# Two-layer perceiver on one core: next query before the first set of turns, output before the second, V kept as masked halves of head pairs

## The chip, the cores and the metric

The kernel runs on 1 core of one Trainium2 chip, as one launch. The metric is the device time in microseconds (us), the median of several executions; lower is better. The engines are named PE (matrix), PEld (the weight loads of PE), DVE (vector), ACT (scalar), POOL (GpSimd) and SP (which issues DMAs).

## The reference, cut to what matters

`x` has 32 batches of 64 rows of 256 numbers, the context has 32 batches of 256 rows, all in float32. Six steps follow one another, each adding to `x`:

```
x = x + cross0(norm(x), ctx)       # 16 heads of 16, 64 queries on 256 keys
x = x + self0(norm(x))             # groups of 64 rows attend to themselves
x = x + experts0(x)                # best 2 of 8 experts
x = x + cross1(norm(x), ctx, mask) # as cross0, with a pad mask and a source mask
x = x + self1(norm(x))             # causal
x = x + experts1(x)                # each expert takes its best rows
```

An attention layer computes `softmax(q k^T / 4) v` for each head and multiplies the joined heads by an output matrix.

## The kernel before

Rows of `x` are worked on in 16 tiles of 128, that is two batches each. Every layer is written out by hand, once for each engine (`cross_tensor`, `cross_scalar`, `cross_vector`, `cross_gpsimd`, and `self_...`), and each engine works through its own list in the order written. Semaphores tie the lists together; no scheduler changes the order. The tiles of a cross layer run in hardware loops of two tiles. C0, S0, C1, S1 stand below for cross0, self0, cross1, self1.

The 16 heads are taken in 8 pairs of 32 columns. A matmul whose result has 32 rows uses one of four column groups of PE, so four pairs work beside one another. In a cross layer a batch goes through these steps, with the names of the code:

- `transpose_y` (L184), `query` (L191): the normed rows of the next tile are turned and multiplied by the query weights. ACT copies the turned rows out (`yT`, L326) and the query (`query`, L332); POOL spreads it over head pairs (`spread`).
- `key` (L200), `value` (L207): keys and values of the context, the value in two halves `k`.
- `scores` (L221): eight matmuls into the four banks of the PSUM tile `scores`. DVE takes maxima (`maxima`; L439 in C0, L448 and L454 in C1), ACT the exponentials (`exps`, L353).
- `turns` (L235): 16 transposes of the probabilities, again into the banks of `scores`. In C0 a bank is free only when the exponentials of the scores that stand in it are done. DVE copies banks 0 and 1 out (`first_turns`, L465), ACT banks 2 and 3 (`second_turns`, L361). In C1 the maxima write the masked scores to SBUF, so a bank is free after DVE.
- `product` (L248): probabilities times V, 16 matmuls, each with the 32 columns of a head pair as weights and 128 moving columns (64 queries of the even head, 64 of the odd). Half of each result is of no use: even-head rows with odd-head queries and the reverse. L255 then spreads the reciprocals of the row sums. DVE joins the halves with two masks and scales them (`context`: L473, L474, L477).
- `output` (L262): the output weights, for the tile before.

PE always works on two batches in turn: the scores of batch b, then the turns and the product of batch b-1.

The self layers do the same on 64 keys: L700 scores, L709 turns, L722 spread of reciprocals, L731 product (weights of 64 rows and 32 columns, so eight matmuls work beside one another), L907, L908, L910 context.

The trace shows two records for each float32 matmul and its weight load (16 matmuls stand as x32); transposes have one.

Of the kernel before, what the change touches and what calls it, by code (L numbers as in the profile page):

```python
# [17 lines left out]
B = 32  # L18
# [100 lines left out]

CROSS = ["yT_in_psum", "yT_ready", "q_in_psum", "q_ready", "qbd_ready", "k_in_psum", "k_ready", "v_in_psum",  # L120
# [6 lines left out]
def cross_sync(nc, sp, m, L, s, next_to_load=None, more_loads=None):  # L127
# [11 lines left out]
    def next_loads(t, odd):  # L139
        for c in range(BT):  # L140
            b = t * BT + c
            sp.wait_ge(s.v_in_psum, L.done * B + b - 3)
# [5 lines left out]
    if L.ctx_free is not None:  # L148
        sp.wait_ge(L.ctx_free, B)
# [22 lines left out]
def cross_tensor(nc, pe, m, L, s):  # L172
# [31 lines left out]
    def value(odd, c, k):  # L204
        slot = odd * BT + c
        for d in range(DC):
            last = nc.tensor.matmul(m.ring[1][:, k * D:(k + 1) * D], m.ctxT[:, slot, d, k * P:(k + 1) * P],  # L207
                                    L.wv[:, d, :], start=d == 0, stop=d == DC - 1)
        if k == KT - 1:
            last.then_inc(s.v_in_psum, 1)  # L210

    def scores(b, c, after_scores=False):
# [3 lines left out]
        for g in range(DC):  # L216
            for j in range(PG):
# [3 lines left out]
                last = nc.tensor.matmul(m.scores[:, j * 512 + g * S2:j * 512 + (g + 1) * S2], m.qbd[rows, 0, c, g, :],  # L221
# [17 lines left out]
    def product(b, c, first=False):  # L239

        for g, ready in enumerate((s.pT_first_ready, s.pT_second_ready)):
# [24 lines left out]
    def tile(t, odd, first=False, last=False):  # L266
        b = t * BT
        ahead = first and L.early
        scores(b, 0)
        if not ahead:  # L270
            key(t, odd, 1)
            if not first:
                pe.wait_ge(s.v_ready, L.done * B + b)
            value(odd, 0, 0)
        if not first:
            turns(b - 1, 1, b)
        if not ahead:
            value(odd, 0, 1)
        if not first:
            product(b - 1, 1)  # L280
        scores(b + 1, 1, first)
# [11 lines left out]
        value(odd, 1, 1)  # L293
        product(b, 0, first)

    if L.early:
        pe.wait_ge(L.weights_loaded, 16)
        key(0, 0, 0)
        value(0, 0, 0)
        value(0, 0, 1)  # L300
# [16 lines left out]
    pe.wait_ge(s.v_ready, L.done * B + B)  # L317
# [5 lines left out]
def cross_scalar(nc, act, m, L, s):  # L323
# [4 lines left out]
    def query(t):  # L328

        act.wait_ge(s.q_in_psum, L.done * NT + t + 1)  # L330
        for g in range(DC):
# [32 lines left out]
    def tile(t, first=False, last=False):  # L364
        b = t * BT
        exps(b, 0, range(2))
        if L.masked and not (first and L.early):
            key(b + 1, 1)
        if not first and L.masked:
            second_turns(b - 1)  # L370
        exps(b, 0, range(2, PG))
# [1751 lines left out]
```

## Time and profile before

| what | us |
|---|---|
| median of 3 runs (lowest, highest) | 1255.04 (1249.38, 1257.49) |
| the execution that was profiled | 1256.47 |
| its span, first to last instruction | 1254.6 |
| PE busy, share of the span | 1095.2 (87%) |
| DVE, ACT, POOL busy | 815.4, 702.2, 439.9 |

C0 fills the first 307 us of the span, S0 the time to about 460, the first experts to about 595, C1 to about 895, S1 to about 1052, the second experts the rest. A share of busy time over the whole span mixes these; the stages have to be read one by one.

### The profile page before, as it was taken

The page shows a single profiled execution, that of the slowest core. Times are in us where ns is not written, and L with a number is a line of the kernel's source. Part 1 is how long each engine was busy: PE and PEld are TensorE (multiplying, and loading weights), DVE is VectorE, ACT ScalarE, POOL GpSimd, SP SyncE. Part 2 cuts the span into 40 slices and gives each one's busy share as a digit, 9 for nine tenths or more (in the row PEclk, how much of TensorE's full clock was granted, in tenths as well). Part 3 has the DMA queues.
Part 4 walks back from the last instruction along what each step waited for, and adds up shares of the span by engine and source line. Part 5 has one row for each costly group of instructions (what it writes and reads, how often), then busy time and mean ns, then how long its engine had stood idle before and what let it go on. Part 6 is the DMA issues. An engine that isn't in the chain of part 4 may idle for free.

```text
span 1254.6 us, 35356 instructions
## 1 busy us (share of the span) xinstructions
PE 1095.2 (87%) x12366; PEld 923.6 (74%) x12366; DVE 815.4 (65%) x2708; ACT 702.2 (56%) x2794; POOL 439.9 (35%) x554
## 2 busy tenths in 40 slices
PE   6999999997599975898899999999789987169996
PEld 5888888886488864798688788888567777148885
DVE  4777677676167766464689888888458884774210
ACT  4766766674399951232567667666479993012231
POOL 1211212120656620543554555554233341012331
PEclk9999999999799975899799999999899997559998
DMA  6350010101000010343222221324000003004561
GB/s 199 140 196 30 25 33 25 33 17 37 1 2 2 2 40 29 109 134 102 76 71 73 75 76 59 84 67 176 1 2 3 1 2 119 19 22 158 168 175 17
DMA packets 49722, 81.49 MB, mean 65 GB/s; under 512 B 7505, under 2 KB 39409, under 8 KB 46705
## 3 DMA queue, kind: packets, MB, share of 16 engines
q1 hardware_dynamic: 43168, 66.94, 16.3%
q0 software_dynamic: 6480, 13.57, 4.7%
q8 instruction: 47, 0.77, 0.3%
q14 instruction: 27, 0.21, 0.1%
HBM read 66.86 MB, written 13.63 MB: 64 GB/s over the span
## 4 chain that ended last, share of the span: by engine, by line
PE 45%; ACT 17%; DVE 17%; issue 15%; POOL 5%; DMA 1%; DVEq 1%; POOLq 0%; ACTq 0%
ACT sb_probs L353 8%; ACT sb_probs L826 6%; PE aux L1633 5%; PE scores L1644 4%; PE scores L235 4%; PE aux L248 3%; PE aux L207 3%; PE aux L1230 3%; PE aux L200 3%; PE scores L1240 3%; PE scores L221 3%; DVE sb_probs L448 2%; PE aux L1073 2%; PE scores L700 2%; DVE sb_probs L1441 2%
## 5 line engine op out<-in xcount | busy, mean ns | idle before, releaser
L353 ACT ACTIVATE sb_probs<-sb_probs,sb_neg_max 128x256 f32<-128x256 f32 x256 | 126.8, 501 | 84.1 <-DVE sb_neg_max L454 84.1
L353 ACT ACTIVATE sb_probs<-scores,sb_neg_max 128x256 f32<-128x256 f32 x256 | 118.0, 485 | 58.0 <-DVE sb_neg_max L439 57.9
L573 POOL TENSOR_TENSOR sb_inv_rows<-sb_inv_sum,sb_shapes 128x256 f32<-128x256 f32 x64 | 39.4, 616 | 297.3 <-DVE sb_inv_sum L482 297.3
L235 PE MATMUL scores<-sb_shapes,sb_probs 128*128 128x128 f32 x1024 | 132.1, 276 | 7.7 <-ACT sb_probs L353 7.4
L235 PEld LDWEIGHTS scores<-sb_shapes,sb_probs 128*128 128x128 f32 x1024 | 114.5, 140 | 25.4 <-ACT sb_probs L353 16.0
L207 PE MATMUL aux<-sb_proj,sb_ctx_slots 128*128 128x256 f32 x512 | 131.4, 380 | 0.0
L200 PE MATMUL aux<-sb_ctx_slots,sb_proj 128*128 128x256 f32 x512 | 128.0, 394 | 0.0
L200 PEld LDWEIGHTS aux<-sb_ctx_slots,sb_proj 128*128 128x128 f32 x512 | 95.0, 195 | 21.2 <-issue 10.3
L465 DVE COPY sb_pT<-scores 128x512 f32<-128x512 f32 x128 | 82.2, 683 | 36.0 <-PE scores L235 36.0
L207 PEld LDWEIGHTS aux<-sb_proj,sb_ctx_slots 128*128 128x128 f32 x512 | 92.3, 190 | 10.6 <-issue 0.7
L448 DVE CUSTOM_DVE_ANT_0 sb_probs<-scores,sb_add_mask 128x256 f32<-128x256 f32 x256 | 93.8, 421 | 0.8 <-issue 0.3
L826 ACT ACTIVATE sb_probs<-sb_shifted,sb_neg_tile_max 128x64 f32<-128x64 f32 x256 | 85.1, 333 | 2.4 <-DVE sb_neg_tile_max L883 1.8
L439 DVE TENSOR_REDUCE sb_neg_max<-scores 128x2 f32<-128x512 f32 x128 | 79.4, 683 | 9.1 <-PE scores L221 9.1
L674 PE MATMUL aux<-sb_yT,sb_proj 128*128 128x128 f32 x512 | 71.3, 297 | 15.6 <-DVE sb_V L899 10.3
L248 PE MATMUL aux<-sb_pT,sb_V 128*32 128x128 f32 x2048 | 73.2, 277 | 10.9 <-issue 5.7
L221 PE MATMUL scores<-sb_K,sb_qbd 32*128 32x256 f32 x1024 | 77.4, 408 | 5.2 <-ACT sb_K L339 2.6
L674 PEld LDWEIGHTS aux<-sb_yT,sb_proj 128*128 128x128 f32 x512 | 65.4, 207 | 22.4 <-DVE sb_V L899 11.1
L361 ACT ACTIVATE sb_pT<-scores 128x512 f32<-128x512 f32 x128 | 72.1, 596 | 13.7 <-PE scores L235 13.7
L248 PEld LDWEIGHTS aux<-sb_pT,sb_V 128*32 128x32 f32 x2048 | 50.8, 109 | 37.2 <-issue 26.7
L1001 POOL TENSOR_TENSOR sb_inv_rows<-sb_tile_inv,sb_shapes 128x512 f32<-128x512 f32 x32 | 33.6, 1050 | 124.9 <-DVE sb_tile_inv L888 124.9
L1689 ACT ACTIVATE sb_yT_all<-aux,sb_cols 128x256 f32<-128x256 f32 x64 | 30.3, 474 | 82.3 <-PE aux L1633 82.3
L826 ACT ACTIVATE sb_probs<-scores,sb_neg_tile_max 128x64 f32<-128x64 f32 x256 | 75.8, 357 | 0.0
(236 smaller groups left out, 2559.4 us busy)
## 6 DMA issues: line engine op xcount, KB each, us to landing
sb_ctx_slots<-in_ctxT SPq DMA_DIRECT2D x64, 256.0 KB, 3.4
sb_w<-in_mix_w SPq DMA_DIRECT2D x16, 1024.0 KB, 7.0
sb_keep_drop<-mask_rows SPq DMA_DIRECT2D x32, 256.0 KB, 3.7
o_rows<-sb_pT SPq DMA_DIRECT2D x39, 128.0 KB, 1.8
sb_w<-in_mix_w SPq DMA_DIRECT2D x2, 2048.0 KB, 7.5
sb_proj<-in_proj SPq DMA_DIRECT2D x3, 1024.0 KB, 6.0
y_rows<-sb_y SPq DMA_DIRECT2D x16, 128.0 KB, 1.7
y_rows<-sb_z SPq DMA_DIRECT2D x16, 128.0 KB, 1.7
```

The source lines that it names most:

```text
L200: last = nc.tensor.matmul(m.ring[0][:, g * S2:(g + 1) * S2], L.wk[:, d, g * P:(g + 1) * P], m.ctxT[:, slot, d, :], start=d == 0, stop=d == ...
L207: last = nc.tensor.matmul(m.ring[1][:, k * D:(k + 1) * D], m.ctxT[:, slot, d, k * P:(k + 1) * P], L.wv[:, d, :], start=d == 0, stop=d == D ...
L221: last = nc.tensor.matmul(m.scores[:, j * 512 + g * S2:j * 512 + (g + 1) * S2], m.qbd[rows, 0, c, g, :], m.K[rows, c, g, :], start=True, s ...
L235: last = nc.tensor.transpose(m.scores[:, r * 512 + n * P:r * 512 + (n + 1) * P], m.probs[:, c, 2 * r + j, k * P:(k + 1) * P], m.ident[:, :])
L248: nc.tensor.matmul(m.context[32 * j:32 * j + 32, g * P:(g + 1) * P], m.V[:, c, k, 32 * p:32 * p + 32], m.pT[:, p // 2, p % 2, k, :], start ...
L353: last = nc.scalar.activation(m.probs[:, c, p, :], source, ACT.Exp, bias=m.neg_max[:, c, 2 * j + g:2 * j + g + 1], accum_out=m.row_sum[:, ...
L361: nc.scalar.activation(m.pT[:, r, :, :, :], m.scores[:, r * 512:(r + 1) * 512], ACT.Identity).then_inc(s.pT_second_ready, 1)
L439: nc.vector.tensor_reduce(m.neg_max[:, c, 2 * j:2 * j + 2], bank, AX_X, ALU.max, negate=True).then_inc(s.max_ready, 1)
L448: nc.vector.tensor_tensor_reduce(out=m.probs[:, c, g * PG + j, :], in0=m.scores[:, j * 512 + g * S2:j * 512 + (g + 1) * S2], in1=m.add_mas ...
L465: nc.vector.tensor_copy(m.pT[:, r, :, :, :], m.scores[:, r * 512:(r + 1) * 512]).then_inc(s.pT_first_ready, 1)
L674: last = nc.tensor.matmul(m.bank[QK][:, at + g * P:at + (g + 1) * P], weight[:, d, g * P:(g + 1) * P], m.yT[:, odd, d, :], start=d == 0, s ...
L826: last = nc.scalar.activation(m.probs[:, odd, p, c * S:(c + 1) * S], source, ACT.Exp, bias=m.neg_tile_max[:, odd, k:k + 1], accum_out=m.ti ...
```

## The change

In a cross layer PE gets another order. `transpose_y` and `query` of the next tile stand in the first half of a tile, between the first scores and the first turns; `output` stays in the second half and moves ahead of the first value half there. ACT's and DVE's lists follow: the copy `yT` stands behind the first bank's exponentials in C0 and ahead of all in C1, the query's copy behind `second_turns`, and in C1 `second_turns` of the first batch stands ahead of the last two banks' exponentials of the second. Norms run two tiles ahead, for which the first DMA brings two tiles of `x`, and the spread query `qbd` is kept twice. DVE adds the value bias in two operations, one for each half `k`, and PE waits for each half by itself.

V is stored 64 columns wide for a head pair: the even head's 16 columns, 32 zeros, the odd head's 16 columns. The zeros are written once, at the start (`memset` of 128x2048). A product is now two accumulating matmuls of 64 moving columns, one with the even head's columns and zeros as weights, one with zeros and the odd head's. The result needs no masks, and `context` is a copy and a multiplication. The self layers get the same product and context, no other order. POOL's loop over tiles in C0 is written out, and two mask buffers share other buffers' place.

```diff
+def head_columns(p, a):
+    return slice(64 * p + 32 * a, 64 * p + 32 * a + 32)
+def heads_apart(V):
+    return V.rearrange("p (n b i) -> p n b i", b=4, i=HD)[:, :, 0:4:3, :]
...
             for k in range(KT):
-                for j in range(PG):
-                    p = g * PG + j
-                    nc.tensor.matmul(m.context[32 * j:32 * j + 32, g * P:(g + 1) * P],
-                                     m.V[:, c, k, 32 * p:32 * p + 32], m.pT[:, p // 2, p % 2, k, :],
-                                     start=k == 0, stop=k == KT - 1)
+                for a in range(2):
+                    for j in range(PG):
+                        p = g * PG + j
+                        nc.tensor.matmul(m.context[32 * j:32 * j + 32, g * S:(g + 1) * S],
+                                         m.V[:, c, k, head_columns(p, a)], m.pT[:, p // 2, p % 2, k, a * S:(a + 1) * S],
+                                         start=k == 0 and a == 0, stop=k == KT - 1 and a == 1)
...
-        scores(b, 0)
+        scores(b, odd, 0)
+        if not last:
+            transpose_y(t + 1)
         if not ahead:
             key(t, odd, 1)
-            if not first:
-                pe.wait_ge(s.v_ready, L.done * B + b)
-            value(odd, 0, 0)
+        if not last:
+            query(t + 1)
+        if not ahead:
+            value(b, odd, 0, 0, ahead=first)
         if not first:
             turns(b - 1, 1, b)
...
         if not last:
-            transpose_y(t + 1)
             key(t + 1, 1 - odd, 0)
-            query(t + 1)
-        pe.wait_ge(s.v_ready, L.done * B + b + 1)
-        value(odd, 1, 0)
-        turns(b, 0, b + 1)
         if not first:
             if not last:
                 pe.wait_ge(s.q_ready, L.done * NT + t + 2)
             output(t - 1)
-        value(odd, 1, 1)
+        value(b + 1, odd, 1, 0)
+        turns(b, 0, b + 1)
+        value(b + 1, odd, 1, 1)
         product(b, 0, first)
...
-        link(nc.vector.tensor_scalar(m.halves[:, 0:DC, :], both[:, :, 0, :], m.even_head[:, :], None, ALU.mult))
-        link(nc.vector.scalar_tensor_tensor(m.both_heads[:, 0:DC, :], both[:, :, 1, :], m.odd_head[:, :],
-                                            m.halves[:, 0:DC, :], ALU.mult, ALU.add))
+        link(nc.vector.tensor_copy(m.unscaled[:, 0:DC, :], both))
...
+            nc.vector.memset(m.V[:, :, :, :], 0.0)
             nc.vector.memset(m.shifted[:, :, :, :], NEG_CAUSAL)
```

PE in the loop of C0, from the first scores of a tile to the first bank's turns. Before:

```order
L221 MATMUL scores<-sb_K,sb_qbd 128x256 x8
L197 ISA
L200 MATMUL aux<-sb_ctx_slots,sb_proj 128x256 x4
L207 MATMUL aux<-sb_proj,sb_ctx_slots 128x256 x2
L228 ISA
L179 ISA
L235 MATMUL scores<-sb_shapes,sb_probs 128x128 x4
```

The same place after (L237 is `scores`, L199 `transpose_y`, L215 `key`, L206 `query`, L224 `value`, L251 `turns`):

```order
L237 MATMUL scores<-sb_K,sb_qbd 128x256 x8
L197 REGISTER_ALU
L199 MATMUL aux<-sb_shapes,sb_y 128x128 x2
L212 ISA
L215 MATMUL aux<-sb_ctx_slots,sb_proj 128x256 x4
L206 MATMUL aux<-sb_yT,sb_proj 128x128 x4
L222 REGISTER_ALU
L224 MATMUL aux<-sb_proj,sb_ctx_slots 128x256 x2
L244 ISA
L194 ISA
L251 MATMUL scores<-sb_shapes,sb_probs 128x128 x4
```

Two transposes and four query matmuls have come between the scores and the turns.

PE further on in that half, from the last bank's turns to the next scores. Before:

```order
L235 MATMUL scores<-sb_shapes,sb_probs 128x128 x4
L207 MATMUL aux<-sb_proj,sb_ctx_slots 128x256 x2
L242 ISA
L248 MATMUL aux<-sb_pT,sb_V 32x128 x16
L255 MATMUL aux<-sb_shapes,sb_inv_rows 32x64 x8
```

After (L265 is the product, L272 the spread of the reciprocals):

```order
L251 MATMUL scores<-sb_shapes,sb_probs 128x128 x4
L222 REGISTER_ALU
L224 MATMUL aux<-sb_proj,sb_ctx_slots 128x256 x2
L258 ISA
L265 MATMUL aux<-sb_pT,sb_V 32x64 x32
L272 MATMUL aux<-sb_shapes,sb_inv_rows 32x64 x8
```

The product has twice the matmuls, each with half the moving columns.

ACT in the loop of C1, the second half of a tile: exponentials (L353), the key's copy (L339), the query's copy (L332) and the copies of turned banks 2 and 3 (L361). Before:

```order
L353 ACTIVATE sb_probs,sb_row_sum<-sb_probs,sb_neg_max 128x256 x4
L337 REGISTER_ALU
L339 ACTIVATE sb_K<-aux,sb_cols 128x256 x2
L332 ACTIVATE sb_q<-aux,sb_cols 128x128 x2
L347 REGISTER_ALU
L353 ACTIVATE sb_probs,sb_row_sum<-sb_probs,sb_neg_max 128x256 x4
L360 ISA
L361 ACTIVATE sb_pT<-scores 128x512
L360 REGISTER_ALU
L361 ACTIVATE sb_pT<-scores 128x512
```

After (the same operations are L372, L358 and L380; the query's copy stands in the first half):

```order
L372 ACTIVATE sb_probs,sb_row_sum<-sb_probs,sb_neg_max 128x256 x4
L356 REGISTER_ALU
L358 ACTIVATE sb_K<-aux,sb_cols 128x256 x2
L379 ISA
L380 ACTIVATE sb_pT<-scores 128x512
L379 REGISTER_ALU
L380 ACTIVATE sb_pT<-scores 128x512
L366 REGISTER_ALU
L372 ACTIVATE sb_probs,sb_row_sum<-sb_probs,sb_neg_max 128x256 x4
```

The copies of the turned banks now stand ahead of the last four exponentials.

## Rows read from the trace of the kernel before

**Rows 1.** Windows: span; PE, PEld, DVE, ACT, POOL busy (instructions); PE clock; DMA; GB/s

```profile
33.40:289.00 255.60, 251.10 (x2886) 207.93 (x2885) 183.92 (x484) 167.53 (x598) 51.64 (x84) 1.00 0.17 59
635.20:853.00 217.80, 213.34 (x2472) 177.89 (x2472) 192.72 (x864) 147.72 (x517) 119.51 (x144) 1.00 0.25 72
```

**Rows 2.** The chain that ended last, in C0 and C1: start, length, what

```profile
51.54 2.49 ACT sb_probs L353 x11
...
270.69 2.49 ACT sb_probs L353 x11
...
635.20 1.67 ACT sb_probs L353 x7
...
817.28 1.68 ACT sb_probs L353 x7
```

**Rows 3.** Timeline of PE in C0: start, busy, instruction [idle before it, released by]

```profile
143.54 1.04 PE L235 MATMUL scores<-sb_shapes,sb_probs 128*128 128x128 f32 x8
144.76 0.66 PE L235 MATMUL scores<-sb_shapes,sb_probs 128*128 128x128 f32 x4 [0.18 <-ACT sb_probs L353]
...
146.16 1.03 PE L207 MATMUL aux<-sb_proj,sb_ctx_slots 128*128 128x256 f32 x4
147.12 1.08 PE L248 MATMUL aux<-sb_pT,sb_V 128*32 128x128 f32 x32
...
148.36 1.15 PE L221 MATMUL scores<-sb_K,sb_qbd 32*128 32x256 f32 x16
...
153.19 2.03 PE L235 MATMUL scores<-sb_shapes,sb_probs 128*128 128x128 f32 x16
155.06 1.03 PE L262 MATMUL aux<-sb_proj,sb_contextT 128*128 128x256 f32 x4
...
158.12 1.15 PE L221 MATMUL scores<-sb_K,sb_qbd 32*128 32x256 f32 x16
...
161.89 1.67 PE L235 MATMUL scores<-sb_shapes,sb_probs 128*128 128x128 f32 x12
...
164.31 1.03 PE L207 MATMUL aux<-sb_proj,sb_ctx_slots 128*128 128x256 f32 x4
```

**Rows 4.** Timeline of ACT in C0, first and last of one set

```profile
160.01 0.47 ACT L353 ACTIVATE sb_probs<-scores,sb_neg_max 128x256 f32<-128x256 f32 x1 [3.42 <-DVE sb_neg_max L439]
...
163.61 0.64 ACT L361 ACTIVATE sb_pT<-scores 128x512 f32<-128x512 f32 x1
```

**Rows 5.** Timeline of PE in C1

```profile
709.80 0.65 PE L248 MATMUL aux<-sb_pT,sb_V 128*32 128x128 f32 x16
710.73 0.65 PE L248 MATMUL aux<-sb_pT,sb_V 128*32 128x128 f32 x16 [0.28 <-ACT sb_pT L361]
...
715.30 1.91 PE L235 MATMUL scores<-sb_shapes,sb_probs 128*128 128x128 f32 x16
717.04 1.03 PE L207 MATMUL aux<-sb_proj,sb_ctx_slots 128*128 128x256 f32 x4
```

**Rows 6.** Timeline of PE in S0

```profile
355.13 0.65 PE L722 MATMUL aux<-sb_shapes,sb_inv_rows 128*32 128x64 f32 x32
355.72 0.67 PE L731 MATMUL aux<-sb_pT,sb_V 64*32 64x128 f32 x32
356.31 2.05 PE L674 MATMUL aux<-sb_yT,sb_proj 128*128 128x128 f32 x16
358.54 1.12 PE L700 MATMUL scores<-sb_K,sb_qbd 32*128 32x64 f32 x32 [0.17 <-ACT sb_probs L826]
```

**Rows 7.** Groups by form: xcount, busy us, mean ns, idle before

```profile
L908 DVE SCALAR_TENSOR_TENSOR sb_both_heads<-aux,sb_shapes,sb_halves 128x256 f32<-128x256 f32 x32 | 15.5, 484 | 1.1
```

**Rows 8.** Timeline of PE in S1

```profile
974.64 0.65 PE L722 MATMUL aux<-sb_shapes,sb_inv_rows 128*32 128x64 f32 x32 [0.57 <-DVE sb_pT L892]
```

**Rows 9.** Timeline of DVE at the start

```profile
1.36 1.76 DVE L2004 MEMSET sb_shifted<- 128x2048 f32 x1 [0.40 <-issue]
...
18.80 0.42 DVE L76 BATCH_NORM_STATS2 sb_stats<-sb_x 128x6 f32<-128x256 f32 x1 [2.12 <-issue]
```

More of the change, by code:

```diff
@@ L220, in scores @@
                 rows = slice(32 * j, 32 * j + 32)
-                last = nc.tensor.matmul(m.scores[:, j * 512 + g * S2:j * 512 + (g + 1) * S2], m.qbd[rows, 0, c, g, :],
+                last = nc.tensor.matmul(m.scores[:, j * 512 + g * S2:j * 512 + (g + 1) * S2], m.qbd[rows, odd, c, g, :],
                                         m.K[rows, c, g, :], start=True, stop=True)
@@ L326, in yT, with query @@
         nc.scalar.activation(m.yT[:, 0, :, :], m.ring[2][:, 0:D], ACT.Identity).then_inc(s.yT_ready, 1)
-    def query(t):
+    def query(t, first=False):
         act.wait_ge(s.q_in_psum, L.done * NT + t + 1)
+        if not first:
+            act.wait_ge(s.qbd_ready, (L.done * NT + t) * BT)
         for g in range(DC):
@@ L365, in tile @@
         b = t * BT
[L366 to L371, printed above, removed]
-        if not first and not L.masked:
-            second_turns(b - 1)
         if not L.masked:
-            key(b + 1, 1)
+            exps(b, 0, range(1))
         if not last:
             yT(t + 1)
-        exps(b + 1, 1, range(2))
-        if not last and L.masked:
-            key(b + 2, 0)
-            query(t + 1)
-        exps(b + 1, 1, range(2, 3))
-        if not last and not L.masked:
-            query(t + 1)
-        exps(b + 1, 1, range(3, PG))
+        exps(b, 0, range(2) if L.masked else range(1, PG))
+        if not (first and L.early):
+            key(b + 1, 1)
+        if not first:
+            second_turns(b - 1)
+        if not last:
+            query(t + 1)
+        if L.masked:
+            exps(b, 0, range(2, PG))
+        exps(b + 1, 1, range(2 if L.masked else PG))
+        if not last:
+            key(b + 2, 0)
         second_turns(b)
-        if not last and not L.masked:
-            key(b + 2, 0)
+        if L.masked:
+            exps(b + 1, 1, range(2, PG))
     if L.early:
@@ L393, in cross_scalar @@
     yT(0)
-    query(0)
+    query(0, first=True)
     if not L.early:
@@ L491, in tile @@
         b = t * BT
+        another = not last and not last_but_one
         maxima(b, 0)
@@ L522, in cross_vector @@
     norm_stats(0, first=True)
-    if L.own_norms is not None:
-        norm_out(0, first=True)
-    dve.wait_ge(L.rows_loaded, 16)
+    norm_out(0, first=True)
     if L.early:
         add_rows(1, 1)
-        value(0, 0)
+    norm_stats(1, first=True)
+    if L.early:
+        for k in range(KT):
+            value(0, 0, k, after=1 - k)
+    norm_out(1)
+    dve.wait_ge(L.rows_loaded, 16)
     tile(0, 0, first=True)
@@ L608, in tile @@
             drop_keys(b + 1, 1)
-        if not last:
-            rstd(t + 1)
-            bias(t + 1)
-            if L.masked:
-                mask(b + 2, 0)
-        scale(b, 0)
+        another = not last and not last_but_one
+        if another and not L.masked:
+            rstd(t + 2)
         if not last:
             spread(t + 1)
-            if L.masked:
-                drop_keys(b + 2, 0)
+        if another and L.masked:
+            rstd(t + 2)
+        if not last and L.masked:
+            mask(b + 2, 0)
+        scale(b, 0)
+        if not last and L.masked:
+            drop_keys(b + 2, 0)
+        if another:
+            bias(t + 2)
     if L.early:
@@ L634, in cross_gpsimd @@
     bias(0)
+    bias(1)
     tile(0, first=True)
-    if L.early:
-        for t in range(1, NT - 2):
-            tile(t)
-    else:
-        with pool.Fori(1, NT - 2) as t:
-            tile(t)
+    for t in range(1, NT - 2):
+        tile(t)
     tile(NT - 2, last_but_one=True)
```

124 lines of the change are left out of this document (68 added, 56 removed).

## Prediction

> **What bounds the kernel now.** I read the stages apart, since the page's shares mix them. The windows over the loops of C0 and C1 [rows 1] show PE busy 251.10 of 255.60 us and 213.34 of 217.80, 98% each, at a granted clock of 1.00. ACT has 66% and 68% there, DVE 72% and 88%. So both cross layers run at PE's pace, and only what shortens PE's list, or the gaps in it, shortens them. The chain of waits returns to the same group of exponentials every second tile: 12 tiles of C0 take 270.69 - 51.54 = 219.15 us, 18.26 each; 10 tiles of C1 take 817.28 - 635.20 = 182.08, 18.21 each [rows 2].
>
> A busy share of 98% hides something. A matmul counts as busy until its result has drained, so a stop of PE shows as a smaller idle time than it costs. I therefore read starts. A set of 16 turns that nothing holds up takes 155.06 - 153.19 = 1.87 us. The set at 143.54 takes 2.62, and PE is released twice in it by exponentials (one of the two rows is shown); the one at 161.89 takes 2.42 [rows 3]. These are the turns in the first half of a tile. They cost 0.75 and 0.55 too much, 0.65 us a tile, though the idle time printed is 0.18 or 0.25 each. The reason is the lead: the held-up turns start 161.89 - 158.12 = 3.77 us behind their scores, the free ones 153.19 - 148.36 = 4.83. The exponentials start 160.01 - 158.12 = 1.89 behind the scores, and the fourth bank is done when ACT goes on at 163.61, 5.49 behind [rows 3, 4]. The fourth bank's turns come 3 x 1.87 / 4 = 1.40 into a set, so a lead of 4.09 is needed.
>
> In C1 a free set takes 717.04 - 715.30 = 1.74 [rows 5]. With two sets in a tile, the stall-free tile is 18.26 - 0.65 - 2 x 0.13 = 17.35 by C0's list, and C1 takes 18.21: it loses 0.86 us a tile. One place of it: the first half of a product starts at 709.80 and the second only at 710.73, released by the copy of turned banks 2 and 3, which stands on ACT behind four exponentials.
>
> **The change, part by part.** *Order, C0.* Transposes and query come into the first half. They are the difference of the two leads, 1.06, so the first half's lead becomes 4.83. The yT copy now sits between the exponentials and puts the fourth bank off by some 0.4, to a need of 4.5; still met. The second half loses these 1.06 and gains output, at most the 1.03 of its row and some 0.85 start to start: a lead of about 4.6, against 4.09. Both sets run free, and the work of PE stays the same. That is -0.65 for each of the 14 tiles that have both neighbours: **-9.1**. What is late next on ACT: second_turns of the first half starts after the exponentials and the key's copy, and must be done half a product after the value half; I count some 0.2 us of room. The new wait is query's, for yT behind the first bank's exponentials: the scores start, 1.89, one bank of (5.49 - 1.89) / 4 = 0.90, and a copy come to about 3.2 behind the scores, where PE arrives after scores, transposes and key at about 3.2. Value and turns are queued behind it. I take 0.04 a tile for both layers, **+1**; up to 0.2 a tile is possible.
>
> *Order, C1.* The copy of turned banks no longer waits for the last four exponentials, which gives back the 0.93 - 0.43 = 0.5 seen above (0.43 is half a product without a stop, worked out below). The other 0.36 lie in small stops in front of output and products; the order frees some of them. I take 0.7, between 0.5 and 0.86, for 14 tiles: **-9.8**. The query's copy and POOL's spread come half a tile earlier and are used in the next tile, so they have more time. The statistics of the norm two tiles on now stand on DVE between the context and the second maxima, and delay those by a few tenths; the turns start later than before behind the scores, so I cost this at nothing, as long as DVE keeps the room that 88% leaves it.
>
> *Twice the matmuls in a product.* This is the large unknown: 64 records of 64 columns for 32 of 128. Product and spread together take 148.36 - 147.12 = 1.24 for 32 x 128 + 16 x 64 = 5120 columns on four groups [rows 3]. In S0, L722 is of the new form exactly, 32 weights and 64 columns: 355.72 - 355.13 = 0.59 for 2048 columns [rows 6]. If time follows columns, 768 steps more cost 0.65: 0.85 ns a step, and 0.16 for the change of shape. L731, with eight matmuls beside one another, has 32 x 128 / 8 = 512 steps as well, and takes 0.59 as well. So 512 steps cost the same with 64 and with 128 columns a matmul; the columns decide, not the records, and the new product, with as many columns, costs **0** in the cross layers. If instead every record had its price, it would be 0.59 / 32 = 18.4 ns and the product would grow; this end is a rival below.
>
> The row speaks against one rule: 32 records of 64 columns in 0.59 us start at most 18.4 ns apart. The Trainium skill, "TensorE: Matmul & The Clock Gate", section "Wait — 56ns, not 53.3ns?", says that starts never come closer than about 25 ns however few the columns. The trace disagrees where four column groups work side by side. An estimate by that page: 64 x 25 = 1.6 us a product, 0.7 more for each of 64, and the whole change would lose by some 30 us.
>
> *Self layers.* Their new product has eight matmuls beside one another with 64 columns, 6.7 ns a record by columns, a pace that no row shows; by 18.4 ns it takes 0.59 more. In S0 PE waits 0.17 for exponentials in each tile [rows 6], which hides that much: between 0 and +0.42 a tile, 0 to +6.7 for 16; nearest to the L731 row, I take **+1**. In S1 PE waits 0.57 for DVE [rows 8], whose list lies between one product and the next spread and loses an operation of 0.48 [rows 7]. Scores and exponentials bound the tile soon after, so I take -0.1 a tile, **-1.5**, between -6.7 and +1.5.
>
> *DVE.* The context's saving in the cross layers and the second value addition are both off PE's path there; each half is copied while PE does turns. I cost them at 0.
>
> *Start.* The new memset has the size of the one at 1.36, 1.76 us, and delays the first norm. But DVE stops for 2.12 us before 18.80, before the statistics of the second tile, which the rest of x feeds [rows 9]. The new list waits for that load at the same place, so most of the delay falls into this stop: **0**, at most +1.8.
>
> Sum: -9.1 + 1 - 9.8 + 1 - 1.5 + 0 = -18.4. The profiled execution took 1256.47, 1.4 over the median, so **1238.1** for an execution like it and about **1237** as a median.
>
> **The rivals.** *The stall in C1 moves to DVE.* At 88% DVE is the next engine; statistics before the second maxima, and two value additions for one, could keep scores' banks or the first copies late. C1 then keeps its 18.21 a tile, and 1237 + 9.8 gives 1247. Against it: DVE loses more than it gets, one context operation of a batch against half an addition.
>
> *The wait only changes its place in C0.* The order does not do what it says if query stands for yT as long as the turns stood for exponentials. The price is the 0.65 a tile again, 1237 + 9.1 = 1246. For it: the two times of 3.2 above are equal within what I can read.
>
> *Every record has a price.* At 18.4 ns the 80 records of product and spread take 1.47 for 1.24: +0.23 for 64 batches, +14.9. S0 gets +6.7 for the +1, S1 1.8 for the -1.5. Together +24: **1261**, slower than before. It decides from about 17.5 ns a record, where the loss equals the gain; at 21 ns, which L722 excludes, it would be over 1% slower. Against it stands that L722 and L731 agree by steps. For it stands that 6.7 ns in the self layers is unseen.
> The Trainium skill, "TensorEngine Tiling (Array Packing)", section "Instruction Overhead", is this rival as a rule: each matmul has about 60 cycles of overhead, so one should not cut a dimension that is already small. 64 columns lie just above that number, so by that page the loss would be small; no row here has fewer.
>
> **How the numbers follow.** Forecast 0.63, C1 on DVE 0.17, C0's wait moved 0.08, a price for records 0.12. The forecast's own range is 1229 to 1246: below, C1 with 0.86 (-2), S1 with up to -5 more; above, the start (+1.8), S0 (+3), query's wait (+4). To hold 8 in 10 the range takes in the two cases at 1246 and 1247 with a few us more: 1229 to 1251. A difference of 1%, 12.6 us, is about what a measurement of this kernel can tell from no change, so faster begins below 1242.5. Nine tenths of the forecast's 0.63 lie there and a little of the cases at 1247: 0.58. Slower by over 1% needs most of the bounds at their bad ends: 0.05. The rest, 0.37, is within 1%.
>
> **What would show it.** In C0 both sets of turns at 1.87 and a tile of 17.6; a product and its spread at 1.24 from start to start, for 80 records. In C1 a product's two halves back to back, and a tile of 17.5. In S0 the wait before L700 gone or smaller. The forecast is wrong if product and spread take over 1.4 us, if PE's rows show a wait of some tenths before query or before the products' second halves, or if C1's tile stays at 18.

## The result, and the profile after

| | before | after |
|---|---|---|
| median (lowest, highest), us | 1255.9 (1249.38, 1257.49) | 1236.62 (1233.05, 1238.44) |
| span of the profiled execution | 1254.6 | 1234.9 |
| ratio, 95% interval | | 0.984 [0.9819, 0.9862] |

The forecast was 1237. Whether it was right for its reasons has to be read by stage. The table takes the starts of the first and last scores of each layer on PE in both traces; "C0" is the time from the fourth scores to the last, "C0 to S0" from there to the first scores of S0; the other layers are taken from their first scores to their last. In the column of the forecast the +1 for query's wait is split over the two cross layers.

| stage, us | before | after | difference | forecast |
|---|---|---|---|---|
| start to the fourth scores | 38.62 | 40.50 | +1.9 | 0 |
| C0 | 256.96 | 249.06 | -7.9 | -8.6 |
| C0 to S0 | 39.04 | 34.88 | -4.2 | |
| S0 | 113.01 | 114.26 | +1.3 | +1 |
| S0 to C1 (first experts) | 155.51 | 154.62 | -0.9 | |
| C1 | 279.38 | 269.64 | -9.7 | -9.3 |
| C1 to S1 | 32.38 | 27.42 | -5.0 | |
| S1, first two tiles | 15.18 | 18.43 | +3.3 | |
| S1, the rest | 101.68 | 105.35 | +3.7 | -1.5 for all of S1 |
| second experts | 222.84 | 220.74 | -2.1 | |

The two cross layers did what was forecast. The rest of the sum did not: S1 and the start are 8.9 worse than before, and stretches that the forecast held for equal are 12.2 better.

Windows of the changed kernel over the two loops, with the columns of [rows 1]:

```profile
31.44:280.08 248.64, 247.37 (x3787) 207.94 (x3781) 176.66 (x470) 165.02 (x602) 50.48 (x82) 1.00 0.19 65
610.05:862.96 252.91, 251.64 (x3910) 215.71 (x3908) 222.97 (x1029) 179.67 (x621) 135.29 (x166) 1.00 0.28 87
```

PE is busy 99.5% now, for 98%. In the chain that ended last, PE's own turns stand where exponentials stood [rows 2]:

```profile
54.35 1.75 PE scores L251 x16
...
267.69 1.75 PE scores L251 x16
...
650.14 1.75 PE scores L251 x16
...
825.42 1.75 PE scores L251 x16
```

12 tiles of C0 take 213.34, 17.78 each for 18.26; 10 tiles of C1 take 175.28, 17.53 for 18.21. One tile of C0 on PE (start, busy, instruction, idle before):

```profile
155.74 1.15 PE L237 MATMUL scores<-sb_K,sb_qbd 32*128 32x256 f32 x16
156.81 0.44 PE L199 MATMUL aux<-sb_shapes,sb_y 128*128 128x128 f32 x2
157.09 1.89 PE L215 MATMUL aux<-sb_ctx_slots,sb_proj 128*128 128x256 f32 x8
158.97 1.16 PE L206 MATMUL aux<-sb_yT,sb_proj 128*128 128x128 f32 x8
159.97 1.03 PE L224 MATMUL aux<-sb_proj,sb_ctx_slots 128*128 128x256 f32 x4
160.83 1.91 PE L251 MATMUL scores<-sb_shapes,sb_probs 128*128 128x128 f32 x16
162.58 1.03 PE L224 MATMUL aux<-sb_proj,sb_ctx_slots 128*128 128x256 f32 x4
163.54 1.10 PE L265 MATMUL aux<-sb_pT,sb_V 128*32 128x64 f32 x64
164.46 0.41 PE L272 MATMUL aux<-sb_shapes,sb_inv_rows 128*32 128x64 f32 x16
164.79 1.15 PE L237 MATMUL scores<-sb_K,sb_qbd 32*128 32x256 f32 x16
...
173.05 0.41 PE L272 MATMUL aux<-sb_shapes,sb_inv_rows 128*32 128x64 f32 x16
173.64 1.15 PE L237 MATMUL scores<-sb_K,sb_qbd 32*128 32x256 f32 x16 [0.19 <-issue]
```

The turns take 162.58 - 160.83 = 1.75 for 2.62 and 2.42 [rows 3]; product and spread 164.79 - 163.54 = 1.25 for 1.24, with twice the product's records. New is the size of the stop at 173.64: 0.59 from the spread's start to the scores in place of 0.33, once in two tiles, that is once in a pass of PE's loop. Before, that place took 0.40 to 0.44.

S1 on PE, and then one place of DVE's list, first before and then after:

```profile
955.23 0.66 PE L746 MATMUL aux<-sb_shapes,sb_inv_rows 128*32 128x64 f32 x32 [0.68 <-DVE sb_pT L918]
955.82 0.95 PE L756 MATMUL aux<-sb_pT,sb_V 64*32 64x64 f32 x64
956.70 2.05 PE L698 MATMUL aux<-sb_yT,sb_proj 128*128 128x128 f32 x16
```

```profile
970.88 0.25 DVE L888 RECIPROCAL sb_tile_inv<-sb_tile_sum 128x16 f32<-128x16 f32 x1
971.05 0.75 DVE L879 COPY_PREDICATED sb_shifted<-sb_shapes,scores 128x512 f32<-128x512 int32 x1
```

```profile
950.86 0.25 DVE L914 RECIPROCAL sb_tile_inv<-sb_tile_sum 128x16 f32<-128x16 f32 x1
951.65 0.74 DVE L905 COPY_PREDICATED sb_shifted<-sb_shapes,scores 128x512 f32<-128x512 int32 x1 [0.55 <-issue]
```

The self product takes 956.70 - 955.82 = 0.88 where it took 0.59, and PE still waits 0.68 for DVE, for 0.57 [rows 8]. DVE had no idle time ahead of the masked copy of the scores before; now it stands idle for 0.55 there.

### The profile page after: what moved, and what is told of

Same layout as the page of the kernel before. It is cut to its first block, busy times and chain, and to the rows that moved or that the text cites. A ratio compares the mean times of both kernels' runs of the same rounds, so it can differ in the third digit from the quotient of the medians.

```text
span 1234.9 us, 41450 instructions
## 1 busy us (share of the span) xinstructions
PE 1089.3 (88%) x15438; PEld 933.1 (76%) x15438; DVE 785.6 (64%) x2677; ACT 701.4 (57%) x2794; POOL 437.7 (35%) x554
## 4 chain that ended last, share of the span: by engine, by line
PE 75%; DVE 10%; ACT 6%; issue 5%; POOL 2%; DMA 1%; DVEq 0%; POOLq 0%; ACTq 0%
PE aux L215 9%; PE scores L251 9%; PE aux L224 9%; PE scores L237 6%; PE aux L265 5%; PE aux L1658 5%; PE scores L1669 4%; ACT sb_probs L852 4%; PE aux L1254 3%; PE aux L206 3%; PE scores L1264 3%; PE aux L698 3%; PE aux L279 2%; PE aux L756 2%; DVE sb_shifted L905 2%
## 5 line engine op out<-in xcount | busy, mean ns | idle before, releaser
L372 ACT ACTIVATE sb_probs<-scores,sb_neg_max 128x256 f32<-128x256 f32 x256 | 117.8, 489 | 94.2 <-DVE sb_neg_max L454 94.2
L372 ACT ACTIVATE sb_probs<-sb_probs,sb_neg_max 128x256 f32<-128x256 f32 x256 | 126.9, 504 | 55.5 <-DVE sb_neg_max L469 55.5
L224 PE MATMUL aux<-sb_proj,sb_ctx_slots 128*128 128x256 f32 x512 | 132.1, 381 | 0.5 <-DVE sb_V L474 0.5
L215 PE MATMUL aux<-sb_ctx_slots,sb_proj 128*128 128x256 f32 x512 | 127.7, 393 | 0.0
L251 PE MATMUL scores<-sb_shapes,sb_probs 128*128 128x128 f32 x1024 | 124.4, 273 | 2.4 <-ACT sb_probs L372 2.4
L251 PEld LDWEIGHTS scores<-sb_shapes,sb_probs 128*128 128x128 f32 x1024 | 115.3, 140 | 11.6 <-ACT sb_probs L372 5.2
L215 PEld LDWEIGHTS aux<-sb_ctx_slots,sb_proj 128*128 128x128 f32 x512 | 94.5, 194 | 21.7 <-issue 10.9
L224 PEld LDWEIGHTS aux<-sb_proj,sb_ctx_slots 128*128 128x128 f32 x512 | 90.6, 191 | 9.8 <-DVE sb_V L474 1.1
L698 PE MATMUL aux<-sb_yT,sb_proj 128*128 128x128 f32 x512 | 72.2, 298 | 15.7 <-DVE sb_V L925 10.3
L698 PEld LDWEIGHTS aux<-sb_yT,sb_proj 128*128 128x128 f32 x512 | 65.8, 208 | 20.1 <-DVE sb_V L925 11.1
L237 PE MATMUL scores<-sb_K,sb_qbd 32*128 32x256 f32 x1024 | 75.5, 408 | 5.0 <-issue 2.5
L265 PEld LDWEIGHTS aux<-sb_pT,sb_V 128*32 128x32 f32 x4096 | 60.2, 110 | 25.3 <-issue 20.2
L380 ACT ACTIVATE sb_pT<-scores 128x512 f32<-128x512 f32 x128 | 70.3, 610 | 11.4 <-PE scores L251 11.2
L474 DVE TENSOR_TENSOR sb_V<-aux,sb_rows 128x256 f32<-128x256 f32 x128 | 53.6, 419 | 35.9 <-PE aux L224 35.0
```

The lines of the kernel that those rows point to most:

```text
L215: last = nc.tensor.matmul(m.ring[0][:, g * S2:(g + 1) * S2], L.wk[:, d, g * P:(g + 1) * P], m.ctxT[:, slot, d, :], start=d == 0, stop=d == ...
L251: last = nc.tensor.transpose(m.scores[:, r * 512 + n * P:r * 512 + (n + 1) * P], m.probs[:, c, 2 * r + j, k * P:(k + 1) * P], m.ident[:, :])
L265: nc.tensor.matmul(m.context[32 * j:32 * j + 32, g * S:(g + 1) * S], m.V[:, c, k, head_columns(p, a)], m.pT[:, p // 2, p % 2, k, a * S:(a ...
L372: last = nc.scalar.activation(m.probs[:, c, p, :], source, ACT.Exp, bias=m.neg_max[:, c, 2 * j + g:2 * j + g + 1], accum_out=m.row_sum[:, ...
L380: nc.scalar.activation(m.pT[:, r, :, :, :], m.scores[:, r * 512:(r + 1) * 512], ACT.Identity).then_inc(s.pT_second_ready, 1)
L698: last = nc.tensor.matmul(m.bank[QK][:, at + g * P:at + (g + 1) * P], weight[:, d, g * P:(g + 1) * P], m.yT[:, odd, d, :], start=d == 0, s ...
```

## Experiments

**Which half of the change brings the gain.** *order_only*: the new order with the old V, product and context.

```diff
-                        nc.tensor.matmul(m.context[..., g * S:(g + 1) * S], m.V[:, c, k, head_columns(p, a)], ...
+                    nc.tensor.matmul(m.context[..., g * P:(g + 1) * P], m.V[:, c, k, 32 * p:32 * p + 32], ...
```

> The new order of all engines, but V in its old form (32 columns for a head pair), the old product of 128 moving columns and the old context of three operations, in all layers; no memset of V. Theory: the gain lies in the order, and the new product only costs. Then the cross loops keep the changed kernel's tile (some 17.7 us in C0, 17.5 in C1), a cross product takes 0.89 from start to start for the new 0.92 (64 x 0.03 = 2 us less), S1 goes back from 8.21 to 7.98 a tile (3 to 4 us, and 3 more if the slow clock at its start goes too), the start is 2 us earlier: 1226 to 1231. Rival: the shorter context is what lets DVE keep up in C1, where it was 88% busy; then C1's tile goes back to 18 or more and the time to 1240 or more.

Measured 1236.53 (0.9852 [0.982, 0.9883]), the changed kernel's time, and not the 1226 to 1231 of the theory. C0 takes 248.86, C1 269.93, S1 7.97 a tile; the start 39.74. The gain in S1 is there, but the stretches behind C0 and C1 are 6.6 longer than in the changed kernel, where PE's granted clock is lower (of which below). Theory and rival both held in part. In C1 DVE's longer context does hold PE up, in every second set:

```profile
714.08 1.91 PE L251 MATMUL scores<-sb_shapes,sb_probs 128*128 128x128 f32 x16
715.86 1.13 PE L224 MATMUL aux<-sb_proj,sb_ctx_slots 128*128 128x256 f32 x4
717.05 1.17 PE L264 MATMUL aux<-sb_pT,sb_V 128*32 128x128 f32 x32
718.04 0.41 PE L271 MATMUL aux<-sb_shapes,sb_inv_rows 128*32 128x64 f32 x16
```

The value half takes 717.05 - 715.86 = 1.19 here for 0.96, the product 0.99 for 0.90: 0.32 a tile. The changed kernel has neither, but its loop's stop takes 0.10 a tile more and its products 0.04. Over ten tiles of C1 that leaves 17.69 a tile here, 17.53 in the changed kernel and 18.17 in the kernel before (18.21 over the ten tiles of [rows 2]). The whole layer comes out level all the same, since up to the fourth scores the changed kernel takes 2.2 us more (25.5 for 23.3). That is no price of its product: *self_wide*, with the same cross layers, takes 23.4 there.

*product_only*: the old order with the new V, product and context.

> The kernel before with the new V, product and context in all layers, in the old order; the value bias is added in two operations behind one another, with one signal at the end. Theory: nothing is gained on PE's path. The cross loops keep 18.26 and 18.21 a tile or get a few hundredths longer (64 x 0.03 = 2 us), S1 loses 0.24 a tile (4 us), S0 about 1, the start 2: 1260 to 1266. Rival: the shorter context feeds the gain in the cross layers' ends and loops too; then it comes out under 1252.

Measured 1254.48 (0.9984 [0.997, 0.9998]), not the 1260 of the theory. C0 stays at 257.11 and S1 goes to 8.21 a tile as expected, but C1 falls to 275.09, 4.3 less, 17.85 a tile: its longer product shrinks from 1.39 to 1.46 down to 1.22. So the shorter context is worth something in C1, and the self layers take it back. In C0 the order carries the whole gain. In C1, of the 0.64 a tile that the whole change wins, the order alone wins 0.48 and the new product with its context alone 0.32.

**Why the order helps.** *output_late*: only `output` goes back behind the second half's turns.

```diff
-            output(t - 1)
         value(b + 1, odd, 1, 0)
         turns(b, 0, b + 1)
+            output(t - 1)
```

> The changed kernel with the output of the tile before put back behind the second half's turns on PE (transposes and query stay in the first half). Theory of the lead: the second half's turns then start 1.07 + 1.83 + 0.87 = 3.77 us behind their scores, as the first half's did in the kernel before, and stop for the exponentials: 2.4 to 2.6 us a set for 1.75 in C0, 0.65 to 0.9 for each of 14 tiles, 9 to 12 us; C1, where DVE frees the banks, loses little: 1245 to 1249. Rival: what delayed the first half's turns before was its own work on DVE and POOL, not the lead; then nothing changes, 1236 to 1238.

Measured 1283.43 (1.0227 [1.0186, 1.0268]), C0 294.54, C1 270.41:

```profile
150.23 1.68 PE L251 MATMUL scores<-sb_shapes,sb_probs 128*128 128x128 f32 x12
152.16 0.66 PE L251 MATMUL scores<-sb_shapes,sb_probs 128*128 128x128 f32 x4 [0.26 <-ACT sb_probs L372]
152.66 1.03 PE L279 MATMUL aux<-sb_proj,sb_contextT 128*128 128x256 f32 x4
155.68 1.13 PE L224 MATMUL aux<-sb_proj,sb_ctx_slots 128*128 128x256 f32 x4 [1.99 <-DVE sb_V L474]
```

The set takes 152.66 - 150.23 = 2.43, to a hundredth the old stall: the lead decides. The larger cost was not expected: from output to the second value half 3.02 for 0.86. DVE's list in C0 has the addition of output ahead of the first value half, so DVE waits for the output that PE now gives later, and PE waits for the value behind it. In C1, whose DVE list has output later, nothing of this shows. So the experiment costs more than its lead, and most of the 47 us belong to this second wait.

*turns_copied_late*: in C1 ACT copies turned banks 2 and 3 behind all exponentials again.

```diff
+        if L.masked:
+            exps(b + 1, 1, range(2, PG))
         second_turns(b)
-        if L.masked:
-            exps(b + 1, 1, range(2, PG))
```

> The changed kernel with ACT's order of the kernel before in the second half of a tile of C1: the copies of turned banks 2 and 3 behind all exponentials. Theory: the product's second half waits for them again, about 0.5 us for each of 15 tiles, 7 us: 1243 to 1245. Rival: the stops in C1 came from DVE's longer context or from output; then the time stays at 1236 to 1238.

Measured 1259.37 (1.0031 [1.0014, 1.0048]); C1 290.54, C0 unchanged.

```profile
704.55 0.65 PE L265 MATMUL aux<-sb_pT,sb_V 128*32 128x64 f32 x32
706.45 0.65 PE L265 MATMUL aux<-sb_pT,sb_V 128*32 128x64 f32 x32 [1.24 <-ACT sb_pT L380]
706.92 0.41 PE L272 MATMUL aux<-sb_shapes,sb_inv_rows 128*32 128x64 f32 x16
```

The place is the one named, the price three times as large: 2.37 for 0.92, 1.45 in each tile. In the kernel before, ACT's old order cost 0.49 to 0.56 there (1.39 to 1.46 for 0.90). Transposes and query, 0.28 + 0.89, then stood ahead of that product; that they covered the rest is read from the lists, not tested. With PE's new order and the copies late C1 takes 11 us more than before the change; ACT's order had to move with PE's.

**What a record costs.** *quarter_columns*: the cross product in 128 matmuls of 32 columns.

```diff
+            for h in (0, S // 2):
...
-                                         m.V[:, c, k, head_columns(p, a)], m.pT[:, p // 2, p % 2, k, a * S:(a + 1) * S],
+                                             m.pT[:, p // 2, p % 2, k, a * S + h:a * S + h + S // 2],
```

> The changed kernel with the cross product cut once more: 128 matmuls of 32 moving columns in place of 64 of 64, same sums. Theory that a record has a floor of about 13.8 ns (0.88 us for 64 records in the self layers): the product takes 1.77 us from start to start for 0.92, 0.85 more for each of 64 products, 54 us: 1290. Rival, the one on record in the prediction, that steps of columns alone decide: 0.92 again, 1237. Rival with 18.4 ns a record: 2.36, so 92 us more, 1329.

Measured 1262.88 (1.0038 [1.0015, 1.0061]), 26.3 over the changed kernel: neither the 54 of a floor of 13.8 ns nor the nothing of steps alone.

```profile
152.13 1.26 PE L266 MATMUL aux<-sb_pT,sb_V 128*32 128x32 f32 x126
...
153.24 0.41 PE L274 MATMUL aux<-sb_shapes,sb_inv_rows 128*32 128x64 f32 x14
```

The product takes 1.11, 8.7 ns a record; 128 records of 32 columns on four groups are as many steps as before. So a record does have a price, of at most 8.7 ns here, and 64 columns (0.92 / 64 = 14.4 ns) lie above it. Each record has a weight load of its own; no run tells the two apart. The 0.19 a product is 12 of the 26 us. The rest lies elsewhere: 10 us at the heads of the two layers, where PE stops with nothing that releases it, as here in C1 (why, no run shows), and 4 in C0 to S0, of which below.

```profile
658.29 0.71 PE L237 MATMUL scores<-sb_K,sb_qbd 32*128 32x256 f32 x6 [1.50 <-issue]
```

The Trainium skill, "TensorE: Matmul & The Clock Gate", section "Wait — 56ns, not 53.3ns?", has about 25 ns as the least distance of two starts; with four column groups in turn these rows show 8.7, so it does not hold here.

*self_wide*: the self layers alone get the old product and context (their V lies in an unused part of the probabilities' buffer).

```diff
-                                                m.V[tokens, slot // 2, slot % 2, head_columns(p, a)],
+                                            m.probs[tokens, slot // 2, 2 * (slot % 2) + g, P + 32 * j:P + 32 * j + 32],
```

> The changed kernel, but in the two self layers V has 32 columns for a head pair (kept in an unused part of the probabilities' buffer), the product has 128 moving columns and the context three operations. Theory (a record of the self product has a price, since 64 of them took 0.88 us for 0.59 of 32): S1 goes back from 8.21 to 7.98 a tile, 3 to 4 us, S0 gives back about 1; 1231 to 1233, and down to 1229 if the low clock at the start of S1 was a consequence. Rival: S1's tile hangs on DVE's list, whose context is now one operation longer; then S1 stays at 8.2 or gets longer and the time is 1236 to 1240.

Measured 1231.48 (0.9804 [0.9771, 0.9836]), S0 112.48, S1 7.97 a tile in place of 8.21. The product is back at 0.59. DVE has no idle time ahead of the masked copy here, as before the change.

*self_interleaved*: the loops over heads and batches of the self product swapped.

```diff
-            for c, bank in enumerate((TURN0, TURN1)):
-                tokens = slice(c * S, (c + 1) * S)
-                for a in range(2):
+            for a in range(2):
+                for c, bank in enumerate((TURN0, TURN1)):
+                    tokens = slice(c * S, (c + 1) * S)
```

> The changed kernel with one pair of loops swapped in the self layers' product: the four even-head matmuls of batch 0, the four of batch 1, then the odd-head ones of both, instead of even and odd of batch 0 and then of batch 1. Same matmuls, same weights, same number of records. Theory: the odd-head matmul of a batch adds to the same rows of PE and the same result as the even-head one just ahead of it and has to wait for it, so only four matmuls run beside one another; 64 records by four are 64 x 64 / 4 steps of 0.846 ns, 0.87 us, which is the 0.88 measured. Interleaved, eight run side by side and the product takes 0.59 to 0.65; S1 goes back to 7.98 a tile, S0 gets 1 us shorter, 1231 to 1233. Rival: a record has a price of 13.8 ns whatever its order; then 0.88 stays, and the time is 1236 to 1237.

Measured 1232.57 (0.9824 [0.9799, 0.9849]).

```profile
950.41 0.86 PE L756 MATMUL aux<-sb_pT,sb_V 64*32 64x64 f32 x64
951.20 2.05 PE L698 MATMUL aux<-sb_yT,sb_proj 128*128 128x128 f32 x16
```

The product takes 0.79: 0.09 of the 0.29 belong to the order, and a steady tile of S1 goes from 8.21 to 8.12. The theory explains a third. The other 0.20 came with twice the records of this form (64 rows, 32 columns of weights), 12.3 ns each; no run took it apart further. The total fell by more than these 0.09 a tile can give. S1 without its first two tiles is no shorter (105.52 for 105.35), since single tiles are up to 1.2 longer; most of the difference lies in S1's first two tiles (15.58 for 18.43) and in S0, not in the product.

**What the changed kernel left lying.** *yT_first*: in C0 the copy of the turned rows ahead of all exponentials.

```diff
-        if not L.masked:
-            exps(b, 0, range(1))
         if not last:
             yT(t + 1)
-        exps(b, 0, range(2) if L.masked else range(1, PG))
+        exps(b, 0, range(2) if L.masked else range(PG))
```

> The changed kernel with the copy of the turned rows ahead of all exponentials in C0, as it stands in C1. Theory: the query waits for this copy in C0; the key before it takes 1.88 for 1.83 and the query 1.00 for the 0.89 of C1, 0.15 us a tile. With the copy ahead of the exponentials both go back, 14 x 0.15 = 2 us: 1234 to 1235. The exponentials start 0.1 later, and the turns' lead of 4.8 has room for that. Rival: the exponentials' delay reaches the turns; then it is 1236 to 1240.

Measured 1230.0 (0.9797 [0.9766, 0.9828]), less than the theory's 1234; C0 245.95 for 249.06. The rest of the difference lies in stretches that the edit doesn't touch.

```profile
155.31 1.89 PE L215 MATMUL aux<-sb_ctx_slots,sb_proj 128*128 128x256 f32 x8
157.04 1.05 PE L206 MATMUL aux<-sb_yT,sb_proj 128*128 128x128 f32 x8
157.93 1.03 PE L224 MATMUL aux<-sb_proj,sb_ctx_slots 128*128 128x256 f32 x4
```

Key and query take 1.73 + 0.89 for 1.88 + 1.00: the wait for yT was about 0.25 a tile (0.26 in the one shown), though the changed kernel's rows print no idle time at L206.

*late_memset*: the causal buffer's memset moved from the start to the head of S0.

```diff
-            nc.vector.memset(m.shifted[:, :, :, :], NEG_CAUSAL)
...
+    if not L.causal:
+        nc.vector.memset(m.shifted[:, :, :, :], NEG_CAUSAL)
     norm(2, 0)
```

> The changed kernel without the memset of the causal buffer (128x2048, 1.76 us) at the start; DVE does it ahead of the first norm of S0, where it waits 12.8 us for POOL. Theory: the first norm stands right behind the memsets, so it starts 2.14 us earlier and so does the first pair of scores; the first exponentials, values and the second tile follow: 2 us of the 1.9 by which the start got longer, 1234 to 1235. Rival: the load of x, the key's context or the rows' load is what the start waits for next; then the start keeps its 40.5 and the time 1236 to 1237.

Measured 1233.17 (0.9825 [0.98, 0.9849]), which the interval doesn't tell from the changed kernel. The start went from 40.50 to 40.21 only: the rival.

```profile
5.92 0.17 DVE L2042 TENSOR_SCALAR sb_cols<-sb_cols 128x14 f32<-128x14 f32 x1 [1.70 <-DMA sb_cols<-in_cols]
6.14 0.42 DVE L76 BATCH_NORM_STATS2 sb_stats<-sb_x 128x6 f32<-128x256 f32 x1
```

DVE now waits 1.70 for a small load, which stands on the queue behind the load of two tiles of x. *order_only*, which has no memset of V, shows the same: a wait of 1.81 there, and its first statistics start at 6.25, for 6.45 in the changed kernel and 4.31 before.

*unrolled*: PE's loops of the cross layers written out.

```diff
-    with pe.Fori(0, NT // 2 - 1) as i:
-        for c in range(2):
-            tile(i * 2 + 1 + c, 1 - c)
+    for t in range(1, NT - 1):
+        tile(t, t % 2)
```

> The changed kernel with the tiles 1 to 14 of both cross layers written out on PE, in place of a loop of two tiles. Theory: the stop of 0.25 us that the changed kernel shows ahead of the scores of every second tile, with nothing that releases it, is the jump back of PE's loop; it goes, 7 times in each layer, 14 x 0.25 = 3.5 us: 1233. Rival: it is the fetching of new instructions as such; then the stops come back elsewhere, or more of them, since no instruction is met twice, and the time is 1236 or more.

Measured 1232.39 (0.981 [0.9779, 0.9842]); C0 247.52, C1 266.42, every spread 0.33 to 0.34. The stop was the loop's. Its size goes with the product: 0.40 to 0.46 from spread to scores at the jump with the old product (the kernel before, *order_only*), 0.59 to 0.66 with the new one, which has twice the matmuls (the changed kernel, *product_only*). Why, no run shows. The page of this run shows what it costs instead, packets and MB of instructions, 57 and 0.93 in the changed kernel:

```profile
q8 instruction: 108, 1.77, 0.6%
```

**Together.** *best* has the new cross product, the wide self product, the early copy, loops written out and the late memset; *best_wide* the same with the old product everywhere.

> The changed kernel with four of the edits together: the copy of the turned rows first in C0, the cross loops of PE written out, the wide product and three-operation context in the self layers alone, the causal buffer's memset late. From the changed kernel's 1236.6 by the rows of the single runs: C0 -3.1 for the copy and -1.5 for the loop, C1 -3.2, S1 -0.24 a tile or 4, S0 -0.5, start -0.3: 1224, if none of them is hidden by another. Rival: with PE's stops gone ACT or DVE becomes the bound in the cross layers (ACT's exponentials, DVE's masked maxima in C1), and it stays at 1228 or more.

> The same four edits with the old V, product and context in the cross layers as well, that is the order alone and no padded V. Theory: in C1 the context of three operations holds PE up by some 0.3 us a tile (as the kernel with the order alone showed beside the stop of its loop), 4 us, and a product is 0.03 shorter, 2 us for both layers: 2 us behind the kernel with the new cross product, 1226. Rival: once the loops are written out DVE has room and the new product has no use: 1222 to 1224, level with it or ahead.

Measured 1221.28 (0.9732 [0.9713, 0.9751]) and 1227.32 (0.9782 [0.9757, 0.9807]). C0 takes 244.15 and 244.03, C1 266.53 and 270.53: with no other stop left the new product and its short context are worth 4.0 in C1 (17.39 a tile for 17.69), and nothing in C0. The profiled execution of *best* is the fastest of its runs, and 5.5 of its gain lie in the second experts, where nothing was changed; the median is the number to use.

## Why the prediction came out right, and where it was wrong

*Order, C0 (-9.1): right in mechanism and nearly in size.* Both sets of turns run free, at 1.75; the 1.87 that I took for a free set still held a stop, so PE won 0.88 a tile instead of 0.65. It gave back 0.4: 0.25 in query's wait for yT (0.14 of it shows at the key ahead of query, 0.10 at query), 0.11 at the loop's jump, 0.04 in the products. "I take 0.04 a tile" for query's wait was the term that was too low, and yT_first's 0.25 lies over the bound of 0.2 given. That the two errors nearly cancel is luck.

*Order, C1 (-9.8): right in the main place, and in size partly by luck.* A tile takes 17.53 for a forecast of 17.5, and turns_copied_late shows that ACT's order is the condition. But the order alone reaches 17.69. The rest of the way comes from the shorter context, which the prediction called "off PE's path" and costed at 0: with the old context PE loses 0.32 a tile (order_only), and in the old order the new product and context by themselves win 0.32 (product_only). So DVE was closer to the path than the prediction had it, though the rival that DVE takes the whole stall did not come.

*Twice the matmuls (0): right for the product itself.* 0.92 for 0.90. The rival's 18.4 ns was far too high; quarter_columns puts the price under 9 ns in this form. What the term left out is the longer stop at the loop's jump, 0.10 a tile in C1.

*Self layers: S0 nearly right, S1 wrong.* In S0 the product grew by 0.29 too, and the wait ahead of the scores took up 0.25 of it (product to scores 2.86 for 2.82), as foreseen; a steady tile went from 7.43 to 7.46. The rest of the measured +1.3 is single longer tiles that other runs of the same code lack. S1's -1.5 measured +3.7 without its first tiles. The step that failed is "I take -0.1 a tile": S1 got a saving on DVE's list and nothing for a longer product. Two rings of waits bound its tile and stood almost level, at 7.97 and, worked out from 8.21 - 0.29, at 7.92. One goes through DVE's list from the product's end to the next spread; before the change it had next to no idle time, and it is now shorter by an operation. The other goes from the product over PE's L698 and the scores to DVE's masked copy. It holds the whole product, grew by 0.29, and now bounds the tile at 8.21 for 7.97, with DVE idle for 0.55. "Scores and exponentials bound the tile soon after" named this ring, but gave it no number. The "eight matmuls beside one another" did not hold in full for the order in which they were written.

*Start (0): wrong, +1.9.* The step that failed is "The new list waits for that load at the same place". In product_only, with the memset and the old order, it does: the second statistics start at 19.12 for 18.80 and the start is 0.7 longer. In the new order the second tile's norm stands ahead of the first maxima, the stop of 2.12 is gone, and the first norm has to wait for a load behind that of two tiles even where no memset of V stands ahead of it (order_only, +1.1). Runs with the changed kernel's start took 39.6 to 40.7, so a smaller part of it can't be read.

*What the sum did not have.* The ends of the cross layers got 9.2 shorter. Part may be the change, since output stands ahead of the last turns and context has one operation less; that is read from the lists, not tested. Part is PE's clock. In the stretch behind C0 self_wide runs the changed kernel's code, and PE's granted clock differs (window, its length, PE busy, clock, DMA share, GB/s). The kernel before, behind C0 and behind C1:

```profile
307.58:317.58 10.00, 6.20 (x66) 0.67 0.12 42
894.52:914.90 20.38, 12.36 (x93) 0.67 0.00 1
```

The changed kernel, two windows behind C0, one behind C1, one at the head of S1:

```profile
301.56:311.56 10.00, 5.97 (x108) 1.00 0.07 23
311.56:324.44 12.88, 3.71 (x16) 0.51 0.00 0
874.96:890.38 15.42, 9.53 (x125) 0.83 0.00 2
890.38:908.38 18.00, 15.52 (x212) 0.69 0.00 1
```

self_wide behind C0, and unrolled behind C1:

```profile
300.73:310.73 10.00, 7.67 (x104) 0.66 0.07 24
868.86:886.91 18.05, 12.16 (x124) 0.63 0.01 1
```

At 1.00 (2.4 GHz) C0 to S0 took 34.88, at a mean of 0.66 between the two levels 37.69. In all other runs with the new order it took 35.9 to 39.1, but for late_memset with 34.87, again at 1.00. Behind C1 it is the same in these windows: 27.42 at 0.83, and 30.05 at 0.63 in unrolled, which changes only the loop. At the head of S1 it is the other way round: 0.69 and 18.43, while yT_first has 0.98 there and 15.70. So each of these stretches is some 3 us longer or shorter with the clock, and the one trace of the changed kernel has two of them short and one long. Against runs at a clock as low as before (yT_first 37.26 behind C0, unrolled 30.05 behind C1) the change itself is worth about 4 of the 9.2, by an estimate from these four numbers. Behind PE's long waits (in C0 to S0 PE waits 9.8 for DVE's first value) the clock is at 0.51.

So the total was right partly by luck: -12.2 that were not foreseen met +8.9 on terms that were wrong, and of these about -5 and +3.3 go with the clock. The two cross layers, -17.6 of -19.7, are the part that was understood, but for the context's share in C1.

## What to carry to other kernels

Where one engine is 98% busy, measure the distance from one start to the next for each step and compare the same step in two places; the idle time printed beside the turns was less than what they lost, and nothing was printed beside query. Moving a step on one engine asks for the same move in every list that feeds it: output alone cost 47 us, ACT's copies alone 23. In these two loops, splitting a matmul was free where its columns, divided by those that run side by side, lasted longer than a record's own price (the cross product), and not where they did not (the self product). Before a saving on one engine is booked, look for a second ring of waits close behind the first: S1 had one. And a stretch in which PE first waits can move by 3 us with its clock, so a change of 1% should be read in the loops.

## What was not expected of the hardware

- Four column groups in turn took records of 32 columns every 8.7 ns, of 64 columns every 14.4; with weights of 64 rows 64 columns took 13.7 ns, 12.3 when accumulations on one result did not follow one another.
- At the jump of a loop PE took 0.06 to 0.12 us longer from spread to scores with the old product and 0.25 to 0.32 longer with the new one; written out, with 1.9 times the instructions' bytes, it did not.
- The same code behind C0 ran with PE at 1.00 or at a mean of 0.66, a difference of 2.8 us from one kernel to the next.
